# Eight score units of the fourth batch moved into the first selection, kept in the place of the experts' weights

## The chip, the cores and the metric

The kernel runs on the 8 cores of one Trainium2 chip. Every core works on 4 of 32 independent batches with the same program and the same weights; the cores don't speak to each other. The metric is the time on the device, in microseconds, of the slowest core. The kernel before takes 296.25 us, the median of three runs (296.17 to 298.22).

## The reference, cut to what matters

Each batch is 375 rows of 128 channels. The first layer is attention that picks its rows:

```python
scores = jnp.einsum('bhnd,bhmd->bhnm', q, k) * scale           # 8 heads of 16 channels
M = jnp.max(scores, axis=-1) - jnp.mean(scores, axis=-1)
_, top_idx = jax.lax.top_k(M, n_top)                           # n_top = 93 of 375 rows
attn = jax.nn.softmax(jnp.where(row_sel[..., None], scores, -1000000000.0), axis=-1)
```

Rows that are not picked get a uniform softmax. Then follow a layer norm, a feed-forward of 512 with gelu, a layer norm, a convolution over three rows, a max over pairs of rows with stride 2 (188 rows are left), elu and a layer norm. A second attention of squared distances and a mixture of 8 experts (128 to 512 to 128, the best two of eight weighted by a router) end it. Every expert is computed for every row, and the router's weights, zero for six of eight, multiply the results.

## The kernel before

A core's program has six kinds of stages, each a Python generator per engine: `a` (project batch b to q, k, v, and stack q and k so that a product over 48 rows gives scores that have the mean already taken off), `s` (scores of a batch and their maxima), `c` (choose: pick 93 rows per head), `f` (the attention itself), `k` (the rest, from the feed-forward to the second attention), `g` (router) and `m` (experts). `ORDERS` is a list written out for each engine; the word `s3` means "the next step of stage s for batch 3". Each engine's queue is in order, so this list fixes what stands behind what, and semaphores do the rest. There are two selections: choose 0 for batches 0 to 2 together, choose 1 for batch 3 alone.

A unit of scores is one pair of heads and one third of the rows: two products of 48 x 125 by 48 x 376 on TensorE (PE, L489) into two PSUM banks, and one reduction to the row maxima on VectorE (DVE, L998). A batch has 12 units. For batches 0 to 2 the units alternate between banks 0-1 and 2-3, so that a unit waits for the reduction of the one before the last. The 12 units of batch 3 are made during the attention of batches 0 and 1 in banks 2-3 alone, each waiting for the reduction of the one before it.

Choose 0 begins with three transposes of the maxima (L498), a copy to rows (L1005), and then 12 rounds on VectorE of max8 (L1010) and match_replace (L1014), each waiting for the last. In rounds 8 to 11 TensorE makes one product with ones for each, which nothing reads (`keep_warm`, L432). The results are two masks (L1019, L1020). The attention of a batch opens with mask products (`B`, L519), VectorE multiplies them into the stacks (L1057), and then 12 steps `T` (L533) give transposed scores in two pairs of banks, ACT takes exponentials (L794) of 125 x 750 each, and six steps `V` (L550) multiply them with the values. `E` (L801) copies the sums out, `D` (L557, L1066, L1067) turns and divides, `U` and `O` (L563, L809, L571) project, `N` (L1035 to L1046) normalises, with a root on POOL (L941) between its parts. The rest of batch 0 starts at L592, goes through L600 (feed-forward up), gelu (L828) and L604 (down), and waits for all 48 units' maxima because it uses bank 2.

All loads stand on SP's queue and are issued at the start, the experts' weights (`mw1`, `mw2`, `mb1`, `mb2`) last. Behind them on SP stand the loads and stores of the gates and the outputs. The experts' products (L701, L715) begin after the last exponential.

## Time and profile before

| | us |
|---|---|
| median of three runs (range) | 296.25 (296.17 to 298.22) |
| the profiled execution, its own time | 295.93 |
| its span, slowest core (core 1) | 293.8 |
| spans of the 8 cores | 288.7 to 293.8 |
| busy on core 1: TensorE, VectorE, ACT, POOL | 268.1, 173.0, 158.7, 27.8 |

The page cuts the span into 40 slices of 7.3 us. The clock that TensorE was granted in tenths of full speed, and what the DMA engines did, are in three of its rows. Full speed is 2.4 GHz, and 5 tenths is 1.2 GHz.

```profile
PEclk9957555755897559999999999999999999999997
DMA  4669900000000000000000003000300030003000
GB/s 113 135 159 301 250 11 1 1 0 0 2 0 2 0 0 0 3 0 0 2 0 1 2 2 105 2 0 0 106 15 4 1 104 15 0 2 105 14 0 14
```

The first slices are the projections and scores; choose 0 runs from about 59 to 75.5 us (slices 9 to 11), the attention of batch 0 from there to 88, the experts from 171 to the end. ACT's stack copies are one group in the page:

```profile
L778 ACT ACTIVATE stacks_of_second_group<-ps,ones_of_shifts 128x376 fp32r<-128x376 f32 x16 | 8.2, 572 | 9.2 <-PE ps L469 9.2
```

### The profile page before, as it was taken

The numbers are of one execution on the slowest core, as the hardware profiler recorded it, in microseconds if no ns is written. First come the engines' busy times: TensorE is split into PE (matmuls) and PEld (weight loads), VectorE is DVE, ScalarE is ACT, GpSimd is POOL, SyncE is SP. The second block draws the span as 40 slices with busy tenths as digits, with TensorE's granted clock in tenths as the row PEclk, the third lists the DMA queues.
The fourth block names the chain that finished last, engine by engine and source line by source line (L and its number), as shares of the span: only waits on it lengthen the run. The fifth ranks groups of instructions, "written<-read, shape, count | busy, mean of one in ns | idle before, by whom it ended". The sixth has DMA issues, their size and how long they took to land.

```text
span 293.8 us, 4155 instructions; the slowest of 8 cores (288.7 to 293.8 us)
## 1 busy us (share of the span) xinstructions
PE 268.1 (91%) x1426; PEld 180.0 (61%) x1426; DVE 173.0 (59%) x507; ACT 158.7 (54%) x353; POOL 27.8 (9%) x51
## 2 busy tenths in 40 slices
PE   8598999765999998898998999999999999999992
PEld 4253544243445333443554469878989989998991
DVE  0489678789857694888464565573737631551221
ACT  2634443240485366587688657765556646545550
POOL 7050101000000100211010210020100000000000
PEclk9957555755897559999999999999999999999997
DMA  4669900000000000000000003000300030003000
GB/s 113 135 159 301 250 11 1 1 0 0 2 0 2 0 0 0 3 0 0 2 0 1 2 2 105 2 0 0 106 15 4 1 104 15 0 2 105 14 0 14
DMA packets 9819, 10.83 MB, mean 37 GB/s; under 512 B 2068, under 2 KB 6408, under 8 KB 9800
## 3 DMA queue, kind: packets, MB, share of 16 engines
q1 hardware_dynamic: 9800, 10.59, 12.8%
q8 instruction: 11, 0.18, 0.3%
q14 instruction: 8, 0.07, 0.1%
HBM read 10.18 MB, written 0.41 MB: 36 GB/s over the span
## 4 chain that ended last, share of the span: by engine, by line
PE 77%; DVE 12%; ACT 7%; issue 2%; POOL 0%; ACTq 0%; DVEq 0%; POOLq 0%
PE ps L701 14%; PE ps L715 14%; PE ps L550 6%; PE ps L489 5%; PE ps L600 4%; PE ps L533 4%; PE ps L604 4%; DVE maxes L998 4%; PE ps L621 3%; ACT ex L794 3%; DVE choose_work L1014 2%; PE ps L469 2%; DVE top_v L1010 2%; PE ps L453 2%; PE ps L432 2%; PE ps L455 2%
## 5 line engine op out<-in xcount | busy, mean ns | idle before, releaser
L898 ACT ACTIVATE moe_hidden<-ps,mb 128x188 f32<-128x188 f32 x128 | 45.6, 414 | 27.3 <-PE ps L701 27.0
L998 DVE TENSOR_REDUCE maxes<-ps 125x2 f32<-125x750 f32 x48 | 43.5, 933 | 15.7 <-PE ps L489 15.6
L701 PE MATMUL ps<-h2nT,mw 128*128 128x188 f32 x256 | 51.5, 325 | 0.0
L715 PE MATMUL ps<-moe_hidden,mw 128*128 128x188 f32 x256 | 50.6, 323 | 0.0
L794 ACT ACTIVATE ex<-ps 125x750 f32<-125x750 f32 x48 | 36.3, 796 | 15.5 <-PE ps L533 15.0
L715 PEld LDWEIGHTS ps<-moe_hidden,mw 128*128 128x128 f32 x256 | 42.2, 190 | 1.3
L701 PEld LDWEIGHTS ps<-h2nT,mw 128*128 128x128 f32 x256 | 41.9, 190 | 0.5 <-issue 0.2
L941 POOL TENSOR_TENSOR rstd<-veps,mhalf 94x2 f32<-94x2 f32 (+1 forms) x20 | 15.1, 756 | 186.2 <-DVE veps L1041 186.2
L1207 DVE TENSOR_TENSOR gated<-ps,gate_bc 128x188 f32<-128x188 f32 x28 | 9.9, 352 | 28.1 <-PE ps L715 28.0
L550 PE MATMUL ps<-ex,v 125*32 125x375 f32 x192 | 22.5, 545 | 0.0
L600 PE MATMUL ps<-x1c,w 128*128 128x375 f32 x32 | 14.8, 544 | 3.6 <-ACT hT L828 3.5
L828 ACT ACTIVATE hT<-ps,b 128x375 f32<-128x375 f32 x16 | 9.2, 574 | 12.7 <-PE ps L600 12.6
L489 PE MATMUL ps<-stacks_of_first_group 48*125 48x376 f32 x48 | 13.2, 586 | 2.5 <-ACT stacks_of_first_group L778 1.6
L432 PE MATMUL ps<-ones_f 128*128 128x376 f32 x16 | 10.3, 795 | 5.2 <-DVE choose_work L1014 4.0
L489 PE MATMUL ps<-stacks_of_second_group 48*125 48x376 f32 x48 | 12.2, 513 | 2.4 <-DVE maxes L998 2.1
L778 ACT ACTIVATE stacks_of_second_group<-ps,ones_of_shifts 128x376 fp32r<-128x376 f32 x16 | 8.2, 572 | 9.2 <-PE ps L469 9.2
L489 PEld LDWEIGHTS ps<-stacks_of_first_group 48*125 48x125 f32 x48 | 5.8, 262 | 11.6 <-DVE maxes L998 7.5
L1010 DVE MAX8 top_v<-choose_work 24x8 f32<-24x375 f32 (+1 forms) x22 | 11.8, 539 | 0.6
L489 PEld LDWEIGHTS ps<-stacks_of_second_group 48*125 48x125 f32 x48 | 5.7, 236 | 10.1 <-DVE maxes L998 7.4
L1014 DVE MATCH_REPLACE8 choose_work<-top_v,choose_work 24x375 f32<-24x375 f32 (+1 forms) x22 | 11.5, 521 | 0.0
L778 ACT ACTIVATE stacks_of_first_group<-ps,ones_of_shifts 128x376 fp32r<-128x376 f32 x16 | 8.2, 572 | 6.0 <-PE ps L469 6.0
L533 PE MATMUL ps<-stacks_of_first_group 49*125 49x376 f32 x48 | 11.1, 482 | 0.3 <-DVE stacks_of_first_group L1057 0.2
(171 smaller groups left out, 390.9 us busy)
## 6 DMA issues: line engine op xcount, KB each, us to landing
mw<-in_W SPq DMA_DIRECT2D x1, 2048.0 KB
gate_bc<-gate_scratch SPq DMA_DIRECT2D x4, 376.0 KB, 4.8
gate_bc<-gate_scratch SPq DMA_DIRECT2D x4, 282.0 KB, 4.4
x<-in_x SPq DMA_DIRECT2D x4, 187.5 KB
w<-in_ffn_w SPq DMA_DIRECT2D x2, 256.0 KB, 4.6
mask_rows_loaded<-in_consts SPq DMA_DIRECT2D x1, 384.0 KB, 6.0
gate_bc<-gate_scratch SPq DMA_DIRECT2D x4, 94.0 KB, 3.4
out<-h SPq DMA_DIRECT2D x4, 94.0 KB
```

The lines of the kernel that those rows point to most:

```text
L489: last = mm(ps[0:TP, score_banks(n) + j, 0:NE], stack_of(b, p, 0)[rows, TP * t:TP * t + TP], stack_of(b, p, 1)[rows, :], start=True, stop= ...
L533: last = mm(ps[0:TP, turned_banks(u) + i, 0:NE], stack_of(b, 2 * q + k, 1)[rows, TP * t:TP * t + TP], stack_of(b, 2 * q + k, 0)[rows, :], ...
L550: last = mm(ps[32 * i:32 * i + 32, av_bank(b, q), 0:N], v4[b][0:TP, t, QH * q + i, :], ex[0:TP, j % EX, i, 0:N], start=(t == 0), stop=(t = ...
L600: mm(ps[:, banks[f % len(banks)], 0:N], w1[:, 128 * f:128 * f + 128], x1T[w], start=True, stop=True).then_inc(W[f"f{f}"], 1)
L701: last = mm(ps[:, ring_bank(done), NB * k:NB * k + NB], mw1[:, e, 128 * f:128 * f + 128], h2nT[b][:], start=True, stop=True)
L715: last = mm(ps[:, output_bank(b, e), 0:NB], mw2[:, e, f, :], mh[e % 2][:, f, :], start=(f == 0), stop=(f == NF - 1))
L778: fn(stack_of(b, p, k), ps[:, 4 + 2 * (p % 2) + k, 0:NE], ACT.Identity, bias=one_col[:]).then_inc(A["stack"], 1)
L794: fn(ex[0:TP, j % EX, 2 * k:2 * k + 2, 0:N], ps[0:TP, turned_banks(u):turned_banks(u) + 2, 0:N], ACT.Exp, scale=1.0 / float(np.sqrt(DK))). ...
L898: fn(mh[e % 2][:, f, :], ps[:, ring_bank(2 * done + half), NB * k:NB * k + NB], ACT.Relu, bias=mb1[:, NF * e + f:NF * e + f + 1]).then_inc ...
L998: vv.tensor_reduce(maxes[0:TP, t, b, 2 * p:2 * p + 2], ps[0:TP, bank:bank + 2, 0:N], AX.X, ALU.max).then_inc(A["maxed"], 1)
L1010: single(vv.max(top_v[rows], src[rows]))
L1014: single(vv.match_replace(dst[rows], top_v[rows], src[rows], -BIG))
```

## The change

The first eight of the twelve score units of batch 3 are made during choose 0. Three things are needed for that.

- A place. ACT copies each of these units (125 x 750 f32) out of PSUM into SBUF, five into the tile `mw1` and three into `mw2`, where the experts' weights come later (`keep_scores`, new semaphore `A["kept"]`). VectorE reduces these eight from there, at about the same places of its queue as before. The weights' loads on SP now wait until the 44th reduction is done.
- Banks. The eight units alternate between banks 2-3 and 0-1 and wait for ACT's copy, not for VectorE. The first `V` step of batch 0 waits for all eight copies. The keep-warm products go to bank 6 instead of bank 1, and also wait for the last stack.
- Orders. On TensorE eight steps of `s3` move from between the steps of `f0` to between the early steps of `c0`, ahead of the value product of batch 2; the last keep-warm product moves from behind the two mask products to ahead of them; the last four units stay where they were. On ACT the eight copies stand around the last stack copies and ahead of the value copies of batches 2 and 3. On VectorE the last reduction moves from behind to ahead of the last step of batch 0's `N`.

The order of TensorE and ACT is cut below after its changed beginning; the rest of ACT's list is the same words, shifted.

```diff
--- before.py
+++ after.py
@@ -57,6 +57,7 @@
 S_END = S_ONE + 1
 WARM = 4
 LATE_V = 2
+KEPT, KEEP = UNITS * CHOICES[0][1], 8
 WARM_ROUNDS = 4
 
 P_ID, P_W, P_BQ, P_END = 0, 128, 128 + 3 * C, 129 + 3 * C
@@ -73,9 +74,9 @@
     "m3 m3 m3 m3 m3 m3 m3 m3 m3 m3 m3 m3 ",
     "PE":
     "a0 a0 a0 a0 a0 s0 s0 a0 s0 a0 s0 s0 a1 s0 a0 s0 a1 s0 s0 a1 s0 a1 s0 a1 s0 s1 s1 a1 s1 a1 s1 s1 a2 s1 a1 s1 "
-    "a2 s1 s1 a2 s1 a2 s1 a2 s1 s2 s2 a2 s2 a2 s2 s2 a3 s2 s2 a3 s2 s2 a3 s2 s2 s2 a3 c0 a3 a3 a3 c0 c0 c0 c0 c0 "
-    "c0 c0 c0 a2 c0 s3 a3 c0 c0 f0 f0 c0 f0 s3 f0 f0 s3 f0 f0 f0 s3 f0 f0 f0 s3 f0 f0 f0 s3 f0 f0 f0 f0 f0 s3 f0 "
-    "f0 f1 s3 c0 f0 f1 s3 f0 f0 f1 f1 s3 f0 f1 f1 s3 f0 f0 s3 f0 f1 f1 f1 f1 f1 c1 f1 f1 k0 c1 f1 f1 f1 f1 k0 f1 "
+    "a2 s1 s1 a2 s1 a2 s1 a2 s1 s2 s2 a2 s2 a2 s2 s2 a3 s2 s2 a3 s2 s2 a3 s2 s2 s2 a3 c0 a3 c0 s3 s3 a3 a3 c0 s3 "
+    "s3 s3 s3 c0 s3 s3 c0 a2 c0 c0 c0 c0 c0 a3 c0 c0 c0 f0 f0 f0 f0 f0 f0 f0 f0 f0 f0 f0 f0 f0 f0 f0 f0 f0 f0 f0 "
+    "f0 f0 f1 c0 f0 f1 s3 f0 f0 f1 f1 s3 f0 f1 f1 s3 f0 f0 s3 f0 f1 f1 f1 f1 f1 c1 f1 f1 k0 c1 f1 f1 f1 f1 k0 f1 "
     "f1 k0 f1 k0 k0 f1 k0 f2 f1 f1 k0 f2 f1 f2 f1 f2 f2 k0 f1 k0 f1 f1 f2 f2 f2 k0 f2 f2 f2 f2 f2 k1 f2 f2 c1 f2 "
     "f2 f2 k0 f2 k0 f2 c1 k1 k0 f3 f2 k1 c1 f2 f2 k0 k1 k0 k1 f3 c1 k1 f2 k0 k1 f2 f3 f3 k0 k1 f3 f2 f3 f2 k1 f2 "
     "f3 k0 f3 f3 k1 f3 f3 c1 k0 k2 k1 c1 f3 f3 c1 f3 k2 f3 f3 c1 c1 k0 k0 k1 k2 f3 k1 k2 k1 f3 k2 f3 k0 k2 c1 f3 "
@@ -86,17 +87,17 @@
     "k3 m2 m2 k3 m2 m2 m2 m2 m2 m2 k3 m2 m2 m2 m2 g3 m2 m2 m2 m2 m2 m2 g3 m2 m2 m2 m2 m2 m2 m2 g3 m3 m2 m3 m3 g3 "
     "m3 m3 m3 m3 m3 m3 m3 m3 m3 m3 m3 m3 m3 m3 m3 m3 m3 m3 m3 m3 m3 m3 m3 m3 m3 m3 m3 m3 m3 m3 m3 m3 ",
     "ACT":
-    "a0 a0 a0 f0 a0 a0 a1 a0 a1 a1 a1 a1 a2 a1 a2 a2 a2 a2 a3 a3 f0 a3 a3 a3 a2 a3 f0 f0 f0 f0 f0 f0 f0 f0 f0 f0 "
-    "f0 f0 f0 f0 f0 f0 f0 f0 f0 f0 f0 f1 f1 f1 f1 f0 f0 f0 f1 f0 f1 f0 f1 f1 f1 f1 f1 f1 f1 f1 k0 f1 f1 f1 f1 k0 "
...
+    "a0 a0 a0 f0 a0 a0 a1 a0 a1 a1 a1 a1 a2 a1 a2 a2 a2 a2 a3 a3 f0 a3 a3 s3 s3 a3 s3 s3 s3 s3 s3 s3 a2 a3 f0 f0 "
+    "f0 f0 f0 f0 f0 f0 f0 f0 f0 f0 f0 f0 f0 f0 f0 f0 f0 f0 f0 f1 f1 f1 f1 f0 f0 f0 f1 f0 f1 f0 f1 f1 f1 f1 f1 f1 "
...
@@ -108,7 +109,7 @@
     "a0 a0 s0 s0 s0 s0 s0 s0 k0 m0 s0 s0 a1 s0 a1 s0 s0 s0 s1 s1 k1 s1 s1 k0 s1 k2 s1 m0 s1 s1 a2 s1 a2 s1 s1 s1 "
     "s2 m0 s2 s2 s2 s2 s2 s2 s2 a3 s2 a3 k1 s2 k0 s2 s2 k0 c0 c0 c0 c0 c0 k1 c0 c0 c0 k3 k2 c0 c0 k3 c0 c0 c0 c0 "
     "s3 f0 f0 s3 m0 f0 f0 f0 s3 s3 f0 k2 f0 f0 s3 k3 f0 f0 f0 f0 f0 s3 m0 f0 f0 f0 f0 f0 s3 k1 f0 f0 f0 f1 s3 f0 "
-    "f0 f1 s3 f0 f0 f1 f1 f1 s3 f1 f0 s3 f0 f0 s3 c1 f1 c1 f1 f1 k0 k1 f1 c1 c1 c1 f1 k2 f1 f1 c1 f1 f1 c1 c1 f1 "
+    "f0 f1 s3 f0 f0 f1 f1 f1 s3 f1 f0 s3 f0 s3 f0 c1 f1 c1 f1 f1 k0 k1 f1 c1 c1 c1 f1 k2 f1 f1 c1 f1 f1 c1 c1 f1 "
     "f1 c1 f1 c1 f1 f1 k0 f1 f2 f1 f1 k0 f1 f2 f1 f2 k2 f1 k0 f2 f1 f2 f2 k0 f1 f2 f2 c1 k0 f2 c1 f2 k3 f2 c1 k0 "
     "k3 f2 c1 f2 k0 f2 k0 f2 f2 k0 f2 f2 f2 f2 f3 f2 k0 f3 f2 k0 f2 k1 f2 f3 k1 k1 k0 f3 f2 f2 f2 f3 f2 f3 k1 f3 "
     "f3 k0 f3 f3 k0 f3 f3 f3 f3 k1 f3 k1 f3 k0 k1 k0 k1 f3 k0 k1 k2 g0 f3 g0 k2 f3 k1 f3 f3 k2 f3 f3 k2 k1 f3 k1 "
@@ -307,7 +308,7 @@
         s_one = sem("s_ones_of_shifts")
         s_xb = sem("s_output_bias_added")
         A = {n: sem("A_" + n) for n in
-             "x_turned xT kneg q_proj k_proj v_proj q_hi k_hi v q_lo k_lo k_pair q_pair stack scores maxed".split()}
+             "x_turned xT kneg q_proj k_proj v_proj q_hi k_hi v q_lo k_lo k_pair q_pair stack scores kept maxed".split()}
         T = {n: sem("T_" + n) for n in "turned rows chain mask".split()}
         W = {n: sem("B_" + n) for n in
              "bc masked st exp av av_out av_turned rden divided o_turned oT oproj r1 aggr1 veps1 rstd1 xn1 x1_turned x1T "
@@ -347,11 +348,12 @@
             return stacks[b // BG][:, b % BG, p, n, :]
 
         def score_banks(n):
-            return 2 * (n % 2) if n < UNITS * CHOICES[0][1] else 2
-
-        def readers_of_scores(n):
-
-            return max(0, n - 1 if n < UNITS * CHOICES[0][1] else n)
+            return 2 if n >= KEPT + KEEP else 2 * ((n + n // KEPT) % 2)
+
+        def kept_scores(unit):
+            home = (mw1[:].rearrange("p e f -> p (e f)"), mw2[:].rearrange("p e f c -> p (e f c)"))[unit // 5]
+            at = 2 * N * (unit % 5)
+            return home[0:TP, at:at + 2 * N].rearrange("p (j n) -> p j n", j=2)
 
         def stacks_done(n):
 
@@ -392,6 +394,7 @@
                 sp.dma_start(dst, src).then_inc(s_w1, 16)
             for dst, src in loads:
                 sp.dma_start(dst, src).then_inc(s_w, 16)
+            sp.wait_ge(A["maxed"], KEPT + KEEP)
             for dst, src in expert_loads:
                 sp.dma_start(dst, src).then_inc(s_we, 16)
 
@@ -480,8 +483,16 @@
             def scores(b):
                 for unit in range(UNITS):
                     n = UNITS * b + unit
-                    if readers_of_scores(n):
-                        pe.wait_ge(A["maxed"], readers_of_scores(n))
+                    if n >= 2:
+                        pe.wait_ge(A["maxed"], min(n - 1, KEPT))
+                    if n == KEPT:
+                        pe.wait_ge(A["maxed"], KEPT)
+                    if n > KEPT:
+                        pe.wait_ge(T["rows"], 1)
+                    if n >= KEPT + 2:
+                        pe.wait_ge(A["kept"], min(n - KEPT - 1, KEEP))
+                    if n > KEPT + KEEP:
+                        pe.wait_ge(A["maxed"], n)
                     p, t = divmod(unit, NT)
                     pe.wait_ge(A["stack"], stacks_done(HP * b + p + 1))
                     for j in range(2):
@@ -502,7 +513,8 @@
                 for r in range(ROUNDS):
                     if g == 0 and r >= ROUNDS - WARM_ROUNDS:
                         pe.wait_ge(T["chain"], 2 * r)
-                        keep_warm(1)
+                        pe.wait_ge(A["stack"], stacks_done(HP * B))
+                        keep_warm(6)
                     yield
                 yield
 
@@ -539,7 +551,7 @@
                     pe.wait_ge(W["exp"], UNITS * b + 2 * j + 2)
                     pe.wait_ge(A["v"], b + 1)
                     if b == 0 and j == 0:
-                        pe.wait_ge(T["rows"], 1)
+                        pe.wait_ge(A["kept"], KEEP)
                     if b and j == 0:
                         pe.wait_ge(W["divided"], QUADS * b - 1)
                     if j == NT and b == B - 1:
@@ -784,6 +796,13 @@
                 fn(v4[b][0:TP, :, :, 1:1 + DK], ps[0:TP, value_bank(b), 0:NT * C].rearrange("p (t h d) -> p t h d", t=NT, h=H), ACT.Copy).then_inc(A["v"], 1)
                 yield
 
+            def keep_scores(b):
+                for unit in range(KEEP):
+                    n = UNITS * b + unit
+                    act.wait_ge(A["scores"], n + 1)
+                    fn(kept_scores(unit), ps[0:TP, score_banks(n):score_banks(n) + 2, 0:N], ACT.Copy).then_inc(A["kept"], 1)
+                    yield
+
             def attention(b):
                 def T_(u):
                     j, k = divmod(u, 2)
@@ -911,7 +930,7 @@
                         yield
                 yield
 
-            run_in_order("ACT", {"a": project, "f": attention, "k": rest, "g": route, "m": experts})
+            run_in_order("ACT", {"a": project, "s": keep_scores, "f": attention, "k": rest, "g": route, "m": experts})
 
         @block.gpsimd
         def _(pool):
@@ -993,9 +1012,13 @@
                 for unit in range(UNITS):
                     n = UNITS * b + unit
                     p, t = divmod(unit, NT)
-                    dve.wait_ge(A["scores"], n + 1)
-                    bank = score_banks(n)
-                    vv.tensor_reduce(maxes[0:TP, t, b, 2 * p:2 * p + 2], ps[0:TP, bank:bank + 2, 0:N], AX.X, ALU.max).then_inc(A["maxed"], 1)
+                    if not KEPT <= n < KEPT + KEEP:
+                        dve.wait_ge(A["scores"], n + 1)
+                        scores_of = ps[0:TP, score_banks(n):score_banks(n) + 2, 0:N]
+                    else:
+                        dve.wait_ge(A["kept"], n - KEPT + 1)
+                        scores_of = kept_scores(unit)
+                    vv.tensor_reduce(maxes[0:TP, t, b, 2 * p:2 * p + 2], scores_of, AX.X, ALU.max).then_inc(A["maxed"], 1)
                     yield
 
             def choose(g):
```

## Rows read from the trace of the kernel before

**Rows 1.** View of the cores: span, mean granted clock; cores 0, 1 and 7

```profile
core 0: 289.0 us, clock 0.894
core 1: 293.8 us, clock 0.872
...
core 7: 293.2 us, clock 0.878
```

**Rows 2.** Timeline of PE, first L519 and first L604: core 0, core 1, core 7

```profile
75.13 0.95 PE L519 MATMUL ps<-mask,mask_rows 64*128 64x376 f32 x4 [0.20 <-DVE mask L1020]
...
109.85 0.90 PE L604 MATMUL ps<-hT,w 128*128 128x375 f32 x2
...
75.59 0.95 PE L519 MATMUL ps<-mask,mask_rows 64*128 64x376 f32 x4
...
114.62 0.58 PE L604 MATMUL ps<-hT,w 128*128 128x375 f32 x1
...
77.25 0.95 PE L519 MATMUL ps<-mask,mask_rows 64*128 64x376 f32 x4 [0.86 <-DVE mask L1020]
...
114.06 0.90 PE L604 MATMUL ps<-hT,w 128*128 128x375 f32 x2
```

**Rows 3.** Table by stretches: core 1 twice, core 0, core 4 twice, core 3

```profile
88.30:92.30 4.00, 3.40 (x24) 1.51 (x21) 3.89 (x6) 1.14 (x2) 0.00 (x0) 1.00 0.01 4
...
92.30:109.30 17.00, 16.90 (x74) 7.29 (x72) 12.45 (x34) 10.28 (x15) 0.88 (x1) 0.50 0.00 0
...
92.30:109.30 17.00, 13.41 (x86) 5.77 (x88) 14.25 (x39) 10.98 (x17) 0.88 (x1) 1.00 0.00 0
...
95.50:99.50 4.00, 2.42 (x21) 0.89 (x23) 2.41 (x6) 2.46 (x4) 0.87 (x1) 1.00 0.00 0
99.50:106.40 6.90, 6.90 (x30) 2.62 (x22) 6.52 (x18) 5.12 (x7) 0.00 (x0) 0.51 0.00 0
...
93.60:100.40 6.80, 6.80 (x37) 3.42 (x35) 3.92 (x13) 3.32 (x6) 0.88 (x1) 0.50 0.00 0
```

**Rows 4.** Timeline of core 1, ACT in the first batch

```profile
77.84 3.02 ACT L794 ACTIVATE ex<-ps 125x750 f32<-125x750 f32 x4 [3.82 <-PE ps L533]
```

**Rows 5.** Table by stretches, core 1, first batch

```profile
79.50:87.50 8.00, 7.86 (x69) 3.34 (x69) 4.84 (x7) 7.00 (x11) 0.00 (x0) 1.00 0.00 0
```

**Rows 6.** Timeline of core 1, the mask on DVE

```profile
74.95 0.54 DVE L1020 SCALAR_TENSOR_TENSOR mask<-choose_work,choose_rows 24x375 fp32r<-24x375 f32 x1
```

**Rows 7.** Timelines of PE in the first selection: core 1 twice, core 3

```profile
64.02 1.64 PE L476 MATMUL ps<-early,xT 128*125 128x128 f32 x6 [0.96 <-ACT stacks_of_second_group L778]
...
71.22 0.68 PE L489 MATMUL ps<-stacks_of_second_group 48*125 48x376 f32 x2
...
74.07 2.66 PE L432 MATMUL ps<-ones_f 128*128 128x376 f32 x4
```

**Rows 8.** Timeline of core 1, DVE reading PSUM

```profile
117.56 0.61 DVE L1113 SCALAR_TENSOR_TENSOR x1c<-ps,vecs,x1c 128x375 f32<-128x375 f32 x1 [3.79 <-PE ps L604]
```

**Rows 9.** Timelines at the second selection's transposes: core 0, core 1

```profile
98.94 0.48 PE L498 MATMUL ps<-early,maxes 125*8 125x125 f32 x3 [1.47 <-DVE maxes L998]
...
101.01 0.79 PE L498 MATMUL ps<-early,maxes 125*8 125x125 f32 x3
```

**Rows 10.** View of the tile mw, core 1: durations min/median/max, first and last start

```profile
L701 PE MATMUL ps<-h2nT,mw x256: 321/323/427, 171.4 to 284.4; 128*128 128x188 f32 x128
```

**Rows 11.** Same stretch of core 1: all; L432 alone; L489 alone (PE, PEld)

```profile
75.50:79.50 4.00, 3.71 (x17) 1.78 (x16) 3.48 (x4) 1.61 (x3) 0.00 (x0) 1.00 0.02 4
...
75.50:79.50 4.00, 1.06 (x3) 0.30 (x2) 1.00 0.02 4
...
75.50:79.50 4.00, 0.77 (x4) 0.37 (x4) 1.00 0.02 4
```

**Rows 12.** Timeline of core 1 at 1.2 GHz

```profile
98.08 0.99 PE L533 MATMUL ps<-stacks_of_first_group 49*125 49x376 f32 x4
99.00 1.48 PE L550 MATMUL ps<-ex,v 125*32 125x375 f32 x8
```

18 rows, old and new, of the table ORDERS are left out of this document.

## The prediction

> **What bounds the kernel now.** I read the view of the cores first [rows 1]: the longest span, 293.8 us on core 1, goes with the lowest granted clock of TensorE of the three shown, the shortest with the highest. The profiled execution took 295.93 us, 2.13 more than the span of its slowest core, core 1; the median of the runs, 296.25, is 0.32 above that. Next I asked where the cores part. The score transposes into the first selection, and the mask of it, come at about the same time on all; what differs is the stretch from the first mask product (L519) to the first down product of the feed-forward (L604) [rows 2]: 75.13 to 109.85 on core 0 is 34.7 us, 75.59 to 114.62 on core 1 is 39.0, 77.25 to 114.06 on core 7 is 36.8. From L604 to the end all three take 179.1 to 179.2. So the time is set by the mask's arrival plus this stretch, on the worst core.
>
> The table by stretches says why [rows 3]: core 1 fell to 0.50, which is 1.2 GHz, at 92.3 and stayed for 17 us; core 0 ran the same 17 us at 2.4 GHz with TensorE busy 13.41 against 16.90. Core 4 fell after 99.5 for 6.9 us, core 3 after 93.6 for 6.8. Ahead of core 1's fall TensorE had been busy 3.40 of 4 us, ahead of core 4's 2.42 of 4. The level is thus not safe because the engine looks busy: what precedes a fall is mostly short score products on 48 or 49 rows and transposes, with few of the long f32 products among them.
>
> In the first batch's attention (77 to 88) the chain alternates between the exponentials on ACT and the products L533 and L550 that feed them [rows 4]. ACT is busy for 7.00 of 8 us there [rows 5], so the score units of batch 3 (L489), which TensorE makes between these, can cost the chain 1.0 us of the 8 at most.
>
> **The change part by part.**
>
> *Selection, 59 to 75.* VectorE's rounds are untouched and set the mask: L1020 ends at 75.49 on core 1 [rows 6]. TensorE gets eight units there, each at most 0.68 us at 1.2 GHz, what a pair of products shows [rows 7]; ACT gets eight copies of 125x750, at the 0.74 pitch of the exponentials of that shape (3.02 for four) [rows 4]. The two bank pairs and ACT's queue, which also holds the four last stack copies (L778, 574 ns each on the page), let me place the last copy near 70 and the last unit's products near 69.0. Behind them stand batch 2's value product (1.64 for six records), one keep-warm product, batch 3's value product and now three keep-warm products, 1.3 us each at 1.2 GHz (2.66 for two on core 3) [rows 7]. All low, that ends at 69.0 + 2 x 1.6 + 4 x 1.3 = 77.4, which is 1.9 after the mask; where the clock rises a few us before the mask, half of what is left by then is saved, and it ends between 74.6 and 76.4. The first mask products have some 0.3 us of slack, because VectorE reduces the first unit (0.94) before it masks. I take +0.2, ends 0 and +1.9.
>
> *First batch.* Seven units leave this stretch. Following the waits by hand without them, T3 starts 0.1 earlier, T8 0.3, but T9 waits behind the transposes L557, which wait for the copy of the first half, so 0.02 is left there; T10 regains 0.1. The next batch's first mask product comes 0.1 earlier. If all of ACT's idle time went it would be 1.0 [rows 5]. I take -0.1, ends 0 and -1.0.
>
> *VectorE.* It still makes all twelve reductions; eight read from SBUF. No row shows a reduction from there. The nearest pair: a scalar_tensor_tensor of 375 is 0.54 from SBUF [rows 6] and 0.61 from PSUM [rows 8]. So -0.07 each, and only the one between the two masks of batch 1 lies on the path: -0.1; if the source gives nothing, 0; if it halved 0.94, -0.5. The Trainium skill (VectorE: DVE Perf Modes, the perf-mode tier table) gives `tensor_reduce` one rate wherever its operand lies, which would make it the small value.
>
> *The last reduction.* It moves ahead of the normalisation step that waits for POOL. On a core at 2.4 GHz TensorE stood 1.47 us at L498 for it, with the normalisation ahead of it in VectorE's queue [rows 9]; that goes, and with the 0.1 above -1.6 reaches the second selection and the feed-forward of batch 0. On core 1 at 1.2 GHz L498 only took its turn, 101.01, and was not held by VectorE [rows 9]: 0.
>
> *Expert weights.* 4 MB moves from SP's queue at 18.6 behind the 44th reduction, about 90. The old load was over by about 37, so some 20 us; the first product on them is at 171.4 [rows 10], 60 us later. Behind the waiting SP stand only the gates' transfers and the outputs, and the first gate needs the end of batch 0's rest stage, which is later too. Cost 0. Were the load three times slower it would still be hidden. POOL's queue is unchanged.
>
> *The clock at the first batch.* This decides. Between 75.5 and 79.5 core 1 had, of TensorE's 3.71 busy us, 1.06 in keep-warm products and 0.77 in units of batch 3 [rows 11]. The change takes both away: the last keep-warm product now stands ahead of the mask products, and the units are gone. What is left of 4 us is the mask products and the T steps on 49 rows, 3.71 - 1.06 - 0.77 = 1.9 us, a little more where records overlap. That is less than the 2.42 after which core 4 fell, with the same light products. The moment at which a core's level changes differs from core to core, as rows 3 show, so I expect a majority of the cores to fall to 1.2 GHz at the start of the first batch. What follows at 1.2 GHz is a round of two T and one V at 0.92 + 1.4 = 2.3 us (starts 98.08 and 99.00, then 1.48 with its tail) [rows 12] against 1.48 of ACT's two exponentials. Core 3 came back after 6.8 us in such work [rows 3], core 1 not in 17. One to two such spells of a few us, less what hides beside ACT, cost 0.9 to 2.2; I take +1.3. Below end: 0, no fall; upper end: low through the whole batch, 6 x (2.3 - 1.5) = +4.8.
>
> **Sum** on core 1: +0.2 - 0.1 - 0.1 + 0 + 1.3 = +1.3; 293.8 becomes 295.1, with 2.13 around it 297.2, and 0.3 up to the median: **297.5 us**. Core 7, with the swap: 293.2 + 0.2 - 0.1 - 1.6 + 1.3 = 293.0, so core 1's kind still sets the time.
>
> **Rivals.**
> *No fall.* The 1.9 us suffice, being followed by V products. Then core 1's kind gives 293.8 + 0.2 - 0.2 + 2.45 = 296.3, and if no core has its 17 us at 1.2 GHz, a core as late as core 7 with core 0's stretch sets the time: 77.25 + 34.7 + 179.15 - 1.4 = 289.7, that is 292.2. For it: no core fell in the first batch before. The Trainium skill (TensorE: Matmul & The Clock Gate, HAM oscillation) ties the fall to long idle gaps of the engine; by it nothing falls here, since no gap in the first batch would reach 1 us. Core 1's fall after 3.40 busy us of 4 [rows 3] speaks against that reading.
> *Low clock through the first batch and on (slower).* Place: T2 of batch 0 to the feed-forward of batch 0. Price: +4.8, less some overlap, so 4, on top of the 17 us of core 1. It decides once any core misses the return within about 10 us of the fall: 293.8 + 4 + 2.45 = 300.3, and on a core whose mask is as late as core 7's 1.7 more, 302. For: one late core suffices. Against: V products are dense there, and core 3 came back in such a mixture [rows 3].
> *The selection overruns.* The copies on ACT pace the units, the last keep-warm product ends 1.9 us after the mask at 1.2 GHz, and the clock stays up because of it. That replaces the +0.2: 296.3 + 1.7 = 298.0.
>
> **How the numbers follow.** Forecast 0.48, own range 295.5 to 299.3. No fall 0.27: about half near 296, half 292 to 293.5. Low through 0.17: 299.3 to 302. Overrun 0.08. A change of 1% (3 us, 293.3 and 299.2) is about what can be told from none. Faster by over 1%: 0.13, all from the second case. Slower: 0.17 from the third and 0.04 of the forecast's upper end, 0.21. Same 0.66. The range cuts the lower half of the fast tail and the top of the slow one: 293.0 to 300.8.
>
> **What would show it.** Granted clock 0.5 on several cores between 79 and 86, after a start at 1.0: the forecast; 1.0 there on all: no fall. L519 by 0.5 us or more behind L1020's end: overrun. DVE idle at L998 gone in the first batch yet batch 1's mask products at most 0.3 earlier relative to batch 0's, where the clock is up: the first batch was never bound by the units. L498 right behind the reduction, 1.5 nearer to the first mask product on cores at 2.4 GHz: the swap. The load near 90 to 110 and L701 not waiting: the weights are free. The prediction is wrong if L604 minus the first L519 shrinks on the slowest core, or if the time goes anywhere after L604.

## The result and the profile after

The changed kernel took 300.35 us (median of 4 runs, 299.87 to 308.19) against 296.22 (296.17 to 298.22) for the kernel before on the same chip; the ratio is 1.0149, interval 1.0103 to 1.0196. It is slower by 1.5%. The forecast of 297.5 named the right event and gave it far too small a price; 300.35 lies in the range, above the forecast's own 295.5 to 299.3 and at the rival's 300.3.

The view of the cores first, three of the eight (span, mean granted clock of TensorE):

```profile
core 0: 297.5 us, clock 0.858
core 1: 298.1 us, clock 0.859
...
core 5: 294.6 us, clock 0.869
```

In [rows 1] the spans lay 4.8 us apart and the clocks went from 0.872 to 0.894. Now all eight are at 0.855 to 0.869: the shortest core of the changed kernel is longer than the longest of before. The page's granted clock, DMA and traffic in 40 slices of 7.45 us, core 1:

```profile
PEclk9855555555969579989999999999999999999998
DMA  4450000000000990000000005000130040003200
GB/s 110 122 154 0 2 0 1 1 0 2 0 0 2 303 258 5 2 1 0 2 0 1 2 1 104 2 0 0 13 107 4 1 103 15 0 0 43 76 0 14
```

The clock comes up in the eleventh slice and dips in the 12th, in the 14th and 15th and in the 18th; the expert weights now travel in the 14th and 15th. Core 1 by stretches, cut where its clock changes (columns: stretch and length, busy time of PE, weight loads, DVE, ACT, POOL with their instructions, granted clock, DMA share, GB/s):

```profile
77.80:81.00 3.20, 1.89 (x10) 1.07 (x10) 3.20 (x4) 0.94 (x2) 0.00 (x0) 1.00 0.00 0
81.00:87.80 6.80, 6.47 (x36) 1.90 (x36) 3.52 (x5) 4.59 (x7) 0.00 (x0) 0.50 0.00 0
87.80:98.20 10.40, 9.03 (x65) 4.20 (x59) 6.35 (x10) 6.82 (x11) 0.00 (x0) 0.99 0.09 22
98.20:108.40 10.20, 10.20 (x48) 4.01 (x46) 6.81 (x20) 4.60 (x7) 0.87 (x1) 0.50 0.98 306
108.40:125.40 17.00, 14.41 (x73) 6.58 (x72) 13.57 (x39) 10.54 (x17) 1.96 (x5) 1.00 0.19 53
125.40:128.80 3.40, 3.40 (x19) 2.03 (x19) 1.92 (x9) 2.68 (x6) 0.07 (x1) 0.50 0.01 2
```

Before, core 1 had one spell at 1.2 GHz, 17 us from 92.3 [rows 3]. Now it has three: 6.8 us in the first batch, 10.2 us at the opening of the second, 3.4 us behind L604. In the first spell TensorE is busy 6.47 of 6.80 us where it would have had gaps at 2.4 GHz, and ACT, busy 7.00 of 8 before [rows 5], drops to 4.59 of 6.80: the chain has moved from ACT to TensorE.

All cores did this. The table is worked out from the timelines: the mean over eight cores of the time between the starts of landmarks in TensorE's queue (lines of before), in us. "Falls" counts, in the one profiled execution of each kernel, the cores whose clock fell after the first selection: in the first batch / at the second batch's opening and in its course (88 to 104) / later than 104. "Sum" is the whole way from the first mask product to the first product of the experts.

| kernel | first mask product to the second batch's (L519) | to the second selection's transposes (L498) | to L592 | to L604 | to L701 | sum | falls |
|---|---|---|---|---|---|---|---|
| before | 12.17 | 12.13 | 1.79 | 9.97 | 56.74 | 92.80 | 0 / 5 / 0 |
| before, its three cores that did not fall after the first selection (0, 2, 6) | 12.19 | 11.64 | 1.55 | 9.36 | 56.74 | 91.5 | |
| after | 13.86 | 12.62 | 2.29 | 10.77 | 58.17 | 97.70 | 8 / 8 / 5 |

The sum grew by 4.9: 1.7 in the first batch, 0.5 to the second selection (in spite of the swap, which should shorten it), 0.5 and 0.8 in the feed-forward, 1.4 after L604. From L701 to the end both kernels take 122.4 on every core. Over the single executions the picture is the same: the mean span of a core was 296.0 us (24 cores of 3 executions) against 291.6 for the kernel before (104 cores of 13, on the chip of the first experiments), the slowest core 298.0 against 294.5. Executions in which the cores of one half of the chip ran longer, at a lower clock, are left out of such means and of the ratios with their intervals, while the medians here and below count every execution. The median grew by 4.1, less than the mean core, since before one core in the eight was often badly hit already.

On the profiled core 1 the balance closes: its first mask product comes at 77.71 instead of 75.59 (+2.12), then +2.10, -0.24, 0, -1.24 and +1.55 make +4.3, which is 298.1 - 293.8. I don't count the +2.12 to the change: this core's output weights landed 1.9 later (18.80 against 16.92 us), a scatter that the kernel before has on another core (core 7: landed at 18.31, first selection from 60.30 on), while the first selection, from its transposes (L498) to the first mask product, takes 16.94 against 17.00. Over eight cores the first mask product is 0.3 later.

The rest of the change did what it says. VectorE's queue and TensorE's first mask product, core 1, timeline (start, length):

```profile
76.34 0.48 PE L435 MATMUL ps<-ones_f 128*128 128x376 f32 x1
...
77.12 0.54 DVE L1043 SCALAR_TENSOR_TENSOR mask<-choose_work,choose_rows 24x375 fp32r<-24x375 f32 x1
77.69 0.93 DVE L1021 TENSOR_REDUCE maxes<-mw 125x2 f32<-125x750 f32 x1
77.71 0.64 PEld L531 LDWEIGHTS ps<-mask,mask_rows 64*128 64x128 f32 x4 [1.50 <-DVE mask L1043]
77.71 0.95 PE L531 MATMUL ps<-mask,mask_rows 64*128 64x376 f32 x4 [0.89 <-DVE mask L1043]
```

TensorE stands 0.89 us waiting for the mask: the last keep-warm product (L435) is over long before, and nothing overran. The groups of DVE's reductions (busy us, mean ns) and of ACT's copies, core 1:

```profile
L1021 DVE TENSOR_REDUCE maxes<-mw 125x2 f32<-125x750 f32 x8 | 7.1, 926 | 0.0
L1021 DVE TENSOR_REDUCE maxes<-ps 125x2 f32<-125x750 f32 x4 | 3.7, 934 | 1.1 <-PE ps L500 1.1
...
L803 ACT ACTIVATE mw<-ps 125x750 f32<-125x750 f32 x8 | 6.0, 805 | 0.9 <-PE ps L500 0.9
```

A reduction from SBUF (mw) takes 926 ns, one from PSUM (ps) 934.

### The profile page after: what moved, and what is told of

Its sections match the earlier page's. It is cut to its first block, busy times and chain, and to the rows that moved or that the text cites. A ratio compares the mean times of both kernels' runs of the same rounds, so it can differ in the third digit from the quotient of the medians.

```text
span 298.1 us, 4177 instructions; the slowest of 8 cores (294.6 to 298.1 us)
## 1 busy us (share of the span) xinstructions
PE 272.7 (92%) x1426; PEld 181.8 (61%) x1426; DVE 172.7 (58%) x507; ACT 164.3 (55%) x361; POOL 27.8 (9%) x51
## 4 chain that ended last, share of the span: by engine, by line
PE 71%; DVE 12%; ACT 7%; SPq 3%; DMA 2%; issue 2%; POOL 1%; ACTq 0%; POOLq 0%
PE ps L713 14%; PE ps L727 14%; PE ps L562 6%; PE ps L500 5%; PE ps L545 4%; PE ps L612 4%; PE ps L616 4%; DVE maxes L1021 3%; ACT ex L813 3%; PE ps L633 3%; PE ps L472 2%; DMA wo<-in_out_w 2%; DVE choose_work L1037 2%; DVE top_v L1033 2%; SPq L392 2%
## 5 line engine op out<-in xcount | busy, mean ns | idle before, releaser
L1021 DVE TENSOR_REDUCE maxes<-ps 125x2 f32<-125x750 f32 x40 | 36.2, 935 | 11.3 <-PE ps L500 11.2
L562 PE MATMUL ps<-ex,v 125*32 125x375 f32 x192 | 24.2, 582 | 0.0
L500 PE MATMUL ps<-stacks_of_second_group 48*125 48x376 f32 x48 | 14.4, 614 | 5.0 <-DVE maxes L1021 2.1
L612 PE MATMUL ps<-x1c,w 128*128 128x375 f32 x32 | 14.0, 520 | 4.4 <-ACT hT L847 4.4
L500 PE MATMUL ps<-stacks_of_first_group 48*125 48x376 f32 x48 | 14.4, 628 | 2.9 <-DVE maxes L1021 1.6
L500 PEld LDWEIGHTS ps<-stacks_of_second_group 48*125 48x125 f32 x48 | 6.6, 275 | 13.3 <-issue 6.7
L545 PEld LDWEIGHTS ps<-stacks_of_first_group 49*125 49x125 f32 x48 | 5.0, 224 | 12.2 <-issue 7.2
```

The lines of the kernel that those rows point to most:

```text
L500: last = mm(ps[0:TP, score_banks(n) + j, 0:NE], stack_of(b, p, 0)[rows, TP * t:TP * t + TP], stack_of(b, p, 1)[rows, :], start=True, stop= ...
L545: last = mm(ps[0:TP, turned_banks(u) + i, 0:NE], stack_of(b, 2 * q + k, 1)[rows, TP * t:TP * t + TP], stack_of(b, 2 * q + k, 0)[rows, :], ...
L562: last = mm(ps[32 * i:32 * i + 32, av_bank(b, q), 0:N], v4[b][0:TP, t, QH * q + i, :], ex[0:TP, j % EX, i, 0:N], start=(t == 0), stop=(t = ...
L612: mm(ps[:, banks[f % len(banks)], 0:N], w1[:, 128 * f:128 * f + 128], x1T[w], start=True, stop=True).then_inc(W[f"f{f}"], 1)
L1021: vv.tensor_reduce(maxes[0:TP, t, b, 2 * p:2 * p + 2], scores_of, AX.X, ALU.max).then_inc(A["maxed"], 1)
```

## Experiments

Twelve kernels ran, each compared with the kernel before on its own chip (medians of before: 296.4, 296.4, 296.96 and 297.01 us). Two theories stood at the start. Mine: all of the loss is the clock, and the first fall comes because the change takes two fillers, the units and the keep-warm product, out of the batch's opening at once. Rivals: one of the two alone does it; the late load, or the swap, shifts the falls; the loss is in the moved work itself.

### Each filler put back: a_warm_behind, a_fill, a_both

a_warm_behind is the changed kernel with the last "c0" of the keep-warm rounds moved back; that product writes to bank 2, so it also waits for the eight copies:

```diff
-... c0 c0 c0 f0 f0 f0 f0 ...
+... c0 c0 f0 f0 c0 f0 f0 ...
```

> The changed kernel with only the last keep-warm product put back behind the mask products of the first batch. Clock theory: fewer than eight cores fall at the start of the first batch, two to six, and the slowest still does, so 298 to 300.3. If the keep-warm's place alone is the cause: none falls, 295.5 to 297. Other theories: 300 to 300.7.

a_fill leaves the order and adds seven unread pairs, shaped like a score unit, where units 37 to 43 had been:

```diff
+            def fill(_):
+                while True:
+                    pe.wait_ge(A["kept"], KEEP)
+                    for j in range(2):
+                        rows = slice(HALF * j, HALF * j + K3)
+                        mm(ps[0:TP, 2 + j, 0:NE], stack_of(B - 1, 0, 0)[rows, 0:TP], stack_of(B - 1, 0, 1)[rows, :], start=True, stop=True)
+                    yield
```

> The changed kernel with only the seven pairs of unread score-shaped products at the places that the units left; the keep-warm product stays ahead of the mask products. Clock theory: only two of the seven lie in the opening that is too light, so most cores still fall, 299 to 300.5. If the missing units alone are the cause: none falls, 295.5 to 297. Other theories: 300 to 300.7.

a_both has both edits. Its seven pairs wait for the copies alone, not for VectorE's reductions as the units of the kernel before did.

> The changed kernel with TensorE's work in the first batch's attention made what it was before: the last keep-warm product again behind the two mask products, and at the seven places that the units left, pairs of products of the same shape (48x125 by 48x376) into banks 2-3 that nothing reads. Everything else of the change stays (copies, late weights, VectorE's order). Clock theory (the loss is the fall to 1.2 GHz at the start of the first batch, caused by the lighter engine): no or almost no core is at 0.5 between 77 and 87, time 295 to 297. Load theory (the experts' weights, now moved at 90 to 110, disturb the second batch) and queue theory (the copies and reduction order cost): 299.5 to 301 as in the changed kernel.

Measured: a_warm_behind 300.79 us, ratio 1.0153 (1.0081 to 1.0224); a_fill 303.5, 1.018 (1.0078 to 1.0281, from two executions, 300.77 and 302.93); a_both 298.23, 1.0038 (1.0000 to 1.0076). In the first batch 7, 6 and 0 of 8 cores fell. For a_warm_behind I had expected two to six, for a_fill a time of 299 to 300.5: one filler alone helped less than I thought. Stretches of a_both, core 1:

```profile
77.80:81.00 3.20, 2.83 (x14) 1.42 (x14) 3.17 (x4) 0.81 (x2) 0.00 (x0) 1.00 0.00 0
81.00:87.80 6.80, 6.47 (x54) 2.81 (x54) 3.91 (x7) 6.30 (x9) 0.00 (x0) 1.00 0.00 0
...
95.00:112.20 17.20, 17.20 (x74) 7.07 (x72) 12.76 (x34) 9.64 (x13) 0.88 (x1) 0.50 0.83 246
```

Against the same stretches of after, TensorE is busy 2.83 instead of 1.89 of the first 3.20 us, the clock stays at 1.0 to 95, and in 6.80 us it gets through 54 recorded products instead of 36, the unread ones counted. The stretch between the two batches' mask products is 12.18 on all cores, as before: that part of the loss is wholly the clock, and it takes both fillers to keep it up. What is left, 1.0038, comes later: all eight cores fall at 92.6 to 95.2 (before: five), three of them for 17 us.

a_fill shows how large the stake is. Its core 2 and its core 3, by stretches:

```profile
75.40:95.80 20.40, 18.08 (x128) 8.76 (x126) 14.78 (x22) 13.12 (x19) 0.00 (x0) 1.00 0.15 51
95.80:116.00 20.20, 17.86 (x105) 7.64 (x103) 17.49 (x52) 12.59 (x19) 0.88 (x1) 1.00 0.52 159
```

```profile
78.60:95.80 17.20, 17.16 (x87) 6.68 (x85) 6.63 (x10) 8.91 (x13) 0.00 (x0) 0.50 0.00 1
...
99.20:116.20 17.00, 17.00 (x74) 7.08 (x72) 12.70 (x34) 9.64 (x13) 0.87 (x1) 0.50 0.80 244
```

The same instructions, in the same execution: after 75.4 core 2 does not fall and needs 90.3 us from the first mask product to L701, core 3 falls twice for 17 us and needs 102.3. The unfallen cores also give an estimate of the change without the clock: 90.3 against 91.5 on the unfallen cores of before, a gain of 1.1 us, with seven unread pairs standing in for the moved units.

### The keep-warm product alone: b_warm_ahead

The kernel before, with only that product moved ahead of the mask products:

```diff
-... a3 c0 c0 f0 f0 c0 f0 s3 ...
+... a3 c0 c0 c0 f0 f0 f0 s3 ...
```

> The kernel before with one edit: the last keep-warm product moved from behind to ahead of the first batch's mask products. Clock theory: the opening loses 0.9 us of full-width products, so some cores fall there that did not before, 297 to 300; the units still stand there, so less than the changed kernel. Other theories: 296.2, within 0.3.

Measured: 303.81 us, 1.0213 (1.0086 to 1.034, from two executions, 300.61 and 305.07). Core 4 by stretches:

```profile
81.40:98.40 17.00, 16.98 (x85) 6.75 (x85) 6.91 (x10) 8.83 (x12) 0.00 (x0) 0.50 0.00 1
...
101.80:119.00 17.20, 17.20 (x74) 7.24 (x73) 12.79 (x34) 9.71 (x14) 0.87 (x1) 0.50 0.00 0
```

Two cores of eight fell in the first batch, one of them through it and again: its span is 303.0. The other six had spans of 289.7 to 292.5. So one product in another place is enough for the slowest core to lose as much as in the whole change, while the mean core (292.6 us in two executions) loses one. Neither filler is "the" cause: with one of them missing 2, 6 or 7 of the eight cores fall in the first batch, with both missing all, with neither missing none.

### Load and swap by themselves: b_load_late, b_swap, b_swap_load

```diff
+            sp.wait_ge(A["maxed"], 44)
             for dst, src in expert_loads:
```

> The kernel before with only the expert weights' load held back until 44 score units are reduced, as the change has it. If the load beside the second batch's opening costs nothing (my theory): 295.5 to 297.5, no more cores with a fallen clock than before (five of eight), the products of 95 to 110 as long. If the load's traffic is what brings the fall to eight of eight or slows the work there: 298 to 301 and falls at 92 to 99 on all.

```diff
-... f1 f0 s3 f0 f0 s3 c1 f1 ...
+... f1 f0 s3 f0 s3 f0 c1 f1 ...
```

> The kernel before with only VectorE's last reduction moved ahead of batch 0's last normalisation step. By the prediction's term: the transposes of the second selection start 1.6 earlier on cores at full clock and 0 on cores at half, 294.5 to 296.5. If something else is late next: no change, 296 to 297. If the earlier opening shifts the fall onto more cores: 297 to 300.

b_swap_load has both edits, and so every part of the change but the moved units with their copies and the new place of the keep-warm product.

> The kernel before with VectorE's swap and the later load of the expert weights, that is every part of the change but the moved score units. If the moved units alone carry the loss: 294.5 to 296 as b_swap. If swap and load together (earlier opening beside the transfer) bring the falls on all eight: 297 to 300.

Measured: b_load_late 296.09 us, 0.9982 (0.9936 to 1.0028); b_swap 295.19, 0.9963 (0.9913 to 1.0013); b_swap_load 296.7, 0.998 (0.9946 to 1.0013). Two cores of b_load_late beside the transfer, core 0 fallen and then core 3, which did not fall:

```profile
93.00:99.80 6.80, 6.80 (x34) 3.04 (x34) 4.12 (x14) 3.42 (x6) 0.87 (x1) 0.50 1.02 328
```

```profile
92.00:109.00 17.00, 13.31 (x84) 5.91 (x82) 14.25 (x39) 11.35 (x17) 0.88 (x1) 1.00 0.78 238
```

At 238 GB/s core 3 does in 17 us what core 0 of the kernel before did there without traffic (13.31 busy against 13.41 [rows 3]), and no more cores fall than before (five). The load is free here. In b_swap the second selection's transposes on core 1, at 2.4 GHz:

```profile
96.16 0.93 DVE L998 TENSOR_REDUCE maxes<-ps 125x2 f32<-125x750 f32 x1
...
97.47 0.48 PE L498 MATMUL ps<-early,maxes 125*8 125x125 f32 x3
```

They start 10.11 us after the second batch's mask product instead of 11.64, without a wait [rows 9]: -1.53. On the cores that fell the stretch is 12.5 to 12.6 against 12.7 to 12.9, -0.1 to -0.4. Five of eight fell, as before. With swap and load cleared, alone and together, the moved units and the moved keep-warm product are left for the loss.

### Why all eight at the second batch's opening: a_both_waits

The edit on a_both: each pair, and the first unit not moved, waits for VectorE as it did before.

```diff
-                while True:
+                for unit in range(1, KEEP):
                     pe.wait_ge(A["kept"], KEEP)
+                    pe.wait_ge(A["maxed"], KEPT + unit)
...
-                    if n > KEPT + KEEP:
+                    if n >= KEPT + KEEP:
                         pe.wait_ge(A["maxed"], n)
```

> The changed kernel with the seven unread pairs and the last keep-warm product as in a_both, where in addition each pair waits for VectorE's reductions as the moved unit did before, and so does the first unmoved unit: TensorE has the order and the waits of the kernel before, and only ScalarE's copies, the reductions' source, VectorE's swap and the later load are left of the change. If TensorE's spacing decides how many cores fall at the second batch's opening: as in the kernel before, about five of eight fall there, for 6.8 us each, and the median is 294.5 to 296.5, near b_swap's. If something else of the change brings it: all eight fall, some for 17 us, 297.5 to 299 as a_both.

Measured: 297.13 us, 0.9999 (0.9961 to 1.0037). Four cores fall instead of eight, one of them for 17 us; the mean core took 290.9 us (72 cores of 9 executions) against 292.7 in a_both (48 of 6), where the mean of before was the same within 0.2 on both chips. Only TensorE's waits differ, and more waits gave the shorter time. Core 0 of a_both at that place,

```profile
92.81 0.44 PE L548 MATMUL ps<-stacks_of_first_group 49*125 49x376 f32 x2 [0.19 <-DVE stacks_of_first_group L1091]
93.86 0.44 PE L501 MATMUL ps<-stacks_of_second_group 48*125 48x376 f32 x2 [0.61 <-DVE maxes L1032]
```

and core 4 of a_both_waits, its first two unmoved units:

```profile
91.63 0.43 PE L501 MATMUL ps<-stacks_of_second_group 48*125 48x376 f32 x2 [0.59 <-DVE maxes L1033]
...
93.33 0.44 PE L501 MATMUL ps<-stacks_of_second_group 48*125 48x376 f32 x2 [0.21 <-DVE maxes L1033]
```

Counted from the second batch's mask product, the second of them starts 4.38 us later in both. In a_both the first one is made 1.2 us earlier (at 90.96, without a wait), and the whole wait, 0.61, stands ahead of the second, 1.1 us ahead of the fall at 94.9; in a_both_waits it is split into 0.59 and 0.21. So the places of the waits change how many cores fall: eight and four in one profiled execution each, and the mean spans say the same. Which feature of the spacing does it, these runs don't say. Of the mean core's 4.9 us, the two fillers of a_both give back 3.7 (97.70 to 93.97 in the sum), and the waits of a_both_waits another 2.0 (to 91.98).

On its unfallen cores the sum is 90.5, 0.6 more than b_swap's 89.9. The unmoved units show where that lies. In b_swap, core 1, one of them starts 0.05 us behind the end of the reduction that it waits for (93.49 + 0.94); in a_both_waits, core 4, 0.25 us behind it (95.47 + 0.94):

```profile
93.49 0.94 DVE L998 TENSOR_REDUCE maxes<-ps 125x2 f32<-125x750 f32 x1 [0.53 <-PE ps L489]
94.48 0.43 PE L489 MATMUL ps<-stacks_of_second_group 48*125 48x376 f32 x2 [0.17 <-DVE maxes L998]
...
95.47 0.94 DVE L1033 TENSOR_REDUCE maxes<-ps 125x2 f32<-125x750 f32 x1 [0.73 <-PE ps L501]
96.66 0.44 PE L501 MATMUL ps<-stacks_of_second_group 48*125 48x376 f32 x2 [0.38 <-DVE maxes L1033]
```

Over the last three units these delays add 0.20, 0.13 and 0.20, most of the 0.6, and the changed kernel shows the same 0.25 where its clock is up. There TensorE's queue holds up to five waits ahead of such a unit where the kernel before has two; that the added waits are the cause was not tested.

### Holding the clock: b_hold, a_hold, b_swap_fill, b_swap_fill5

b_hold and a_hold (from a_both) put an unread keep-warm product ahead of each of the last four units and of the second batch's first value products:

```diff
+            def hold(_):
+                while True:
+                    pe.wait_ge(W["divided"], 1)
+                    keep_warm(0)
+                    yield
```

> The kernel before with only the five unread keep-warm products at the second batch's opening. If filled gaps hold the clock there: fewer cores than the five of eight fall between 92 and 110, spans 289 to 292, median 291 to 295. If not: five or more fall again, 296 to 299.

> The changed kernel with the last keep-warm product behind the mask products, seven unread score-shaped pairs at the moved units' old places, and five further unread keep-warm products (128 rows by 376 columns) in front of the last four score units and of the second batch's first value products. If the clock is the whole loss and TensorE's gaps at the second batch's opening decide it there: the granted clock stays at 1.0 on most cores from 75 to 110, the spans of those cores are 287 to 291, the median 291 to 295 (ratio 0.985 to 0.995). If the fall there is tied to something that the fill does not touch (the expert weights' load beside it, VectorE's order): 8 of 8 cores fall at 92 to 99 again, 298 to 301. If the five products themselves cost (0.6 each on TensorE): f1's opening grows by up to 3 at full clock.

b_swap_fill adds two short ones to b_swap, b_swap_fill5 three more in the feed-forward's waits for ACT:

```diff
+                for columns in (240, 120):
+                    pe.wait_ge(W["divided"], 1)
+                    mm(ps[:, 0, 0:columns], ones_f[:, 0:128], ones_f[:, 0:columns], start=True, stop=True)
+                    yield
+                for columns in (NE, 120, 240):        # b_swap_fill5 only
+                    pe.wait_ge(T["rows"], len(CHOICES))
+                    mm(ps[:, 3, 0:columns], ones_f[:, 0:128], ones_f[:, 0:columns], start=True, stop=True)
+                    yield
```

> b_swap with two short unread products of 240 and 120 columns in TensorE's two waits for VectorE (0.41 and 0.19 in b_swap) ahead of the first two unmoved score units. If they hold the clock in the second batch's opening: fewer than five cores fall there and the median is 292.5 to 294.5, better than b_swap. If they are too little: 295 to 296. If they delay the score units or push a fall to 108 to 125, as b_hold did: 296 to 298.

> b_swap_fill with three more short unread products (376, 120 and 240 columns) in TensorE's waits for ScalarE (0.88, 0.30 and 0.67 in b_swap_fill) ahead of the feed-forward's second, third and fourth products. If waits of that size are what lets the clock fall late: none of the falls at 106 to 117 that five of eight cores of b_swap_fill had (1.5 to 4.6 us each), median 291.5 to 293.5. If they are too little or the fall is due to the waits at 115: one to four cores still fall between 106 and 125, 294.5 to 296.5. If they delay the feed-forward: the stretch from its first to its last product grows by up to 0.5 at full clock.

Measured: b_hold 298.2 us, 1.0017 (0.9978 to 1.0056); a_hold 297.54, 1.0048 (1.0019 to 1.0076); b_swap_fill 296.23, 0.9958 (0.9920 to 0.9996); b_swap_fill5 295.72, 0.9971 (0.9935 to 1.0007). All four did what they were for: no core of theirs fell between 75 and 104. The times that I had given for a held clock, 291 to 295, did not come. a_hold, core 1; then b_swap_fill, core 3:

```profile
75.50:108.60 33.10, 31.17 (x199) 13.86 (x200) 24.62 (x50) 21.21 (x30) 0.88 (x1) 1.00 0.43 128
108.60:115.40 6.80, 6.13 (x15) 1.99 (x15) 4.21 (x12) 3.80 (x6) 0.00 (x0) 0.50 0.00 0
```

```profile
75.70:116.60 40.90, 37.58 (x240) 17.49 (x239) 33.13 (x75) 26.93 (x39) 2.52 (x5) 1.00 0.00 1
116.60:123.40 6.80, 6.80 (x28) 3.68 (x27) 4.18 (x16) 4.20 (x8) 1.16 (x3) 0.50 0.00 1
161.00:164.40 3.40, 3.40 (x13) 0.80 (x12) 2.19 (x10) 0.58 (x1) 0.69 (x1) 0.50 0.02 5
```

But the clock fell later, at 106 to 125 or near 160, where neither the kernel before nor b_swap fell in its profiled execution: on 4, 6, 5 and 5 cores. The five full products also cost 1.6 of TensorE's path (13.27 for 11.64), the two short ones 0.3 (10.37 for 10.11), and the three in the feed-forward nothing (L592 to L604 stays 9.35): with them no core fell at 106 any more, and five still at 117 or 159. Means over the kernels, as in the table above:

| kernel | L519 to L519 | to L498 | to L592 | to L604 | to L701 | sum | falls |
|---|---|---|---|---|---|---|---|
| a_warm_behind | 13.70 | 12.82 | 2.29 | 10.65 | 57.98 | 97.44 | 7 / 8 / 4 |
| a_fill | 15.49 | 12.38 | 1.99 | 10.25 | 57.29 | 97.40 | 6 / 6 / 2 |
| a_both | 12.18 | 13.05 | 1.99 | 10.00 | 56.74 | 93.97 | 0 / 8 / 0 |
| a_both_waits | 12.18 | 11.83 | 1.70 | 9.53 | 56.74 | 91.98 | 0 / 4 / 0 |
| a_hold | 12.18 | 12.95 | 1.55 | 9.83 | 58.08 | 94.58 | 0 / 0 / 6 |
| b_warm_ahead | 13.03 | 12.05 | 1.70 | 9.83 | 56.74 | 93.35 | 2 / 3 / 0 |
| b_load_late | 12.21 | 12.18 | 1.59 | 9.56 | 56.75 | 92.29 | 0 / 5 / 0 |
| b_swap | 12.12 | 11.64 | 1.55 | 9.35 | 56.74 | 91.40 | 0 / 5 / 0 |
| b_swap_load | 12.17 | 11.12 | 1.70 | 9.79 | 57.05 | 91.83 | 0 / 3 / 1 |
| b_hold | 12.14 | 13.27 | 1.55 | 9.56 | 57.67 | 94.19 | 0 / 0 / 4 |
| b_swap_fill | 12.14 | 10.37 | 1.55 | 9.55 | 58.63 | 92.23 | 0 / 0 / 5 |
| b_swap_fill5 | 12.11 | 10.38 | 1.55 | 9.35 | 58.10 | 91.48 | 0 / 0 / 5 |

The best two are b_swap and b_swap_fill, 0.4% under the kernel before; only the second one's interval leaves out 1, and only just. The mean core gives b_swap more weight than its interval: 289.9 us (64 cores of 8 executions) against 291.4 (216 of 27) for before.

## Why the prediction was right and where it was not

**The clock at the first batch: right event, mis-sized term.** The prediction said that of the 4 us around the mask products TensorE would be left busy for 1.9, a little more with overlap. Over the same 4 us, counted from the mask, the trace has 2.35, the last 0.5 of them at 1.2 GHz already; up to the fall it is 1.89 of 3.20. The level falls to 0.50 at 81.1 there and between 78.5 and 81.1 on the eight cores; the sign given was 79 to 86. It said a majority of cores; it was all eight, for 3.4 or 6.8 us. It took +1.3 for the spell. The first batch alone grew by 1.7 (2.1 on core 1), at the upper part of its 0.9 to 2.2. The term went wrong in its scope: it priced one stretch and left the rest of the path as it was. Each core came back and fell again: eight of eight at the second batch's opening (before five), five of eight at 108 to 125, and the mean core lost 0.5 + 0.5 + 0.8 + 1.4 more. The last of these was named as what would make the prediction wrong, and it came. The first spell is not needed for the second: in a_both no core fell in the first batch, and all eight fell at the second batch's opening. The falls after 104 may hang on it, 5, 4 and 2 cores in after, a_warm_behind and a_fill and none in a_both, but b_warm_ahead has none either, so that is not shown. With the unfallen sum of 90.3 (a_fill), the clock costs the mean core 97.7 - 90.3 = 7.4 us after and 92.8 - 91.5 = 1.3 before: by that estimate the term should have been +6.1 on the mean core. On the slowest core it is smaller, since core 1 had lost 95.8 - 91.5 = 4.3 already: 97.9 - 90.3 = 7.6 after, +3.3.

**The rule on idle gaps.** The Trainium skill (TensorE: Matmul & The Clock Gate, HAM oscillation) ties the fall to long idle gaps; the prediction set against it core 1's fall after 3.40 busy us of 4 [rows 3]. The runs agree with the row. Ahead of the first fall of after, core 1, TensorE's gaps are 0.89, 0.86 and 0.41; ahead of the fall of a_both, core 0, at 94.9 they are 0.19 and 0.61. No gap was long; there were several short ones among short products. And a_fill's cores 2 and 3, with the same instructions and waits, differ by two whole spells. A second section of the same page of the Trainium skill (A second HAM failure mode: psum-queue depth-cycling) tells of a kernel in which the engine idles very shortly but often between groups of matmuls, and whose level oscillates. The short gaps here, 0.2 to 0.9 us, look more like that; that they alone brought the falls, no run shows.

**The slower rival.** Its mechanism was low clock through the first batch and on to the feed-forward, on a core that misses the return. After: no core did so; each returned at 83.6 to 87.9. Its time, 300.3, was met by another course, several spells one after the other, so that agreement is luck. The course itself is real and dearer than its +4: a_fill's cores 3 and 4 and core 4 of b_warm_ahead stayed low for 17 us, at +5.6 to +5.8 in the first batch alone (17.6 to 17.8 for 12.0).

**No fall.** a_fill's cores 2 and 6 show what that case would have been: a sum of 90.3 instead of 91.5, the small gain of 1.1.

**The selection.** +0.2, measured 0: 17.03 against 17.05 over the eight cores, with TensorE waiting 0.89 for the mask on core 1. The eight units and copies fit into ACT's and TensorE's idle time there. The overrun did not come: the first mask product stands 0.05 us behind the mask on six cores and 0.35 on two, and so it was in the kernel before (0.4 on its two).

**First batch without its units.** -0.1, measured 0: core 3 of a_warm_behind, which has neither units nor pairs there and did not fall before 93.9, takes 12.17 against 12.17 in the kernel before. It was never bound by them.

**Reductions from SBUF.** -0.07 each, measured -0.01 (926 against 934 ns). The neighbour that I took the term from, an operation with two inputs, was the wrong one. The Trainium skill's rule (VectorE: DVE Perf Modes, the perf-mode tier table), one rate for `tensor_reduce`, agrees with the row.

**The swap.** -1.6 on a core at 2.4 GHz, 0 at 1.2: measured -1.53, and -0.1 to -0.4. In the changed kernel it could not show, because every core was low there; on a_fill's unfallen cores 0.95 of it is left (10.69 for 11.64), after the 0.6 of the slower units.

**The expert weights.** 0, measured 0, both by the profile (303 and 258 GB/s in the 14th and 15th slice, the first product on them at 175.6 and not waiting) and by b_load_late.

**Sum.** The slowest core was taken as core 1's kind, +1.3 and no other. In fact the mean core lost 4.9 and the slowest, in the profile, 2.2 and 2.1 of a late start. With all cores slow, the latest starter sets the time; before, it had to coincide with a long spell. The 0.66 given to a time within 1% leaned on one spell of 0.9 to 2.2 per core; what came had 0.21.

## What to carry to other kernels

Count what TensorE loses, not only what its chain gains: work taken from a stretch that another engine bounds is free only while the granted clock stays, so look at the stretch's clock on every core, before and after. When a stretch lies close to a fall, price the spells behind it as well, on all cores. And try the small order edit by itself: here the swap of two instructions in VectorE's queue took 1.5 us off the path of a core at 2.4 GHz, and the rest of the change had hidden it.

## What the runs showed of the hardware

- One program, one execution, eight cores: 90.3 to 102.3 us for the same stretch (a_fill). A stretch was at 0.5 or at 1.0, and the spells at 0.5 lasted from 3.4 to 17 us.
- A fall costs less than the ratio of the levels: in the kernel before, 6.8 us at 1.2 GHz cost 1.1 to 1.3 us at the second batch's opening (12.70 to 12.89 for 11.64) and 17 us there 4.3 in all (95.76 for 91.46); in the first batch 17 us cost 5.6 to 5.8 (b_warm_ahead and a_fill, 17.6 to 17.8 for 12.0). With VectorE's wait gone (b_swap) the same 6.8 us cost 2.4 (12.5 to 12.6 for 10.11): what a better order gives at 2.4 GHz, it gives back in a spell.
- On a core at 2.4 GHz a score unit started 0.05 to 0.14 us behind the end of the VectorE reduction that it waited for in the kernel before and in b_swap, and 0.25 behind it in a_both_waits, whose queue holds more waits ahead of it.
- More waiting can be faster: a_both_waits differs from a_both by waits alone and its mean core is 1.8 us shorter.
- Filler that kept the clock at one place was followed by falls at later places that had none before (20 of 32 cores over four kernels; one of 32 in before, b_load_late, b_swap and b_swap_load). Whether the filled stretch brings them or only the shifted time of the work, the runs leave open.
